# First batch's k projections and cross values in the first turn, second batch's products in the gaps of the output chain

**Profile.** The page is one execution under the profiler, slowest core; times in us unless marked ns, Lnnn a source line. Parts: engine busy times, 40 slices in busy tenths (PEclk is TensorE's granted clock), DMA queues, the critical chain, the costliest instruction groups (busy, mean ns, idle before and its releaser), DMA issues.

```text
span 1426.2 us, 21413 instructions
## 1 busy us (share of the span) xinstructions
PE 1186.0 (83%) x7586; PEld 499.4 (35%) x7586; DVE 899.1 (63%) x2359; ACT 902.2 (63%) x1023; POOL 436.8 (31%) x506
## 2 busy tenths in 40 slices
PE   5686789888898889978888888988899888889764
PEld 2343333424333343423334243333434233323213
DVE  4637554667566765667566676677656675646655
ACT  5452666685656857667566857578576675656661
POOL 6234113512344222522236122442225222300120
PEclk9797799999999999999999999999999999999896
DMA  5004476474837656475645747376654756688710
GB/s 173 1 1 77 127 170 174 113 205 119 195 108 166 177 131 163 127 174 152 172 115 127 203 124 186 117 151 188 136 161 127 172 138 169 187 197 239 265 58 16
DMA packets 104893, 206.84 MB, mean 145 GB/s; under 512 B 10384, under 2 KB 66320, under 8 KB 104784
## 3 DMA queue, kind: packets, MB, share of 16 engines
q1 hardware_dynamic: 103696, 201.51, 54.3%
q0 software_dynamic: 1088, 3.93, 0.7%
HBM read 184.43 MB, written 20.97 MB: 144 GB/s over the span
## 4 chain that ended last, share of the span: by engine, by line
PE 54%; DVE 22%; ACT 9%; issue 8%; DMA 5%; POOL 2%; SPq 1%; DVEq 0%; ACTq 0%; POOLq 0%
PE psM L1565 18%; PE psO L1723 11%; PE psM L1576 7%; PE psM L1636 6%; PE psS L1702 5%; ACT ex L833 4%; PE psO L1684 4%; PE psS L1669 3%; ACT ex L825 2%; DMA scratch<-stag 2%; DVE mask_t L1007 2%; DMA mask_t<-mask_dram 2%; DVE stag L1111 2%; DVE work L1057 1%; DVE stag L1130 1%
## 5 line engine op out<-in xcount | busy, mean ns | idle before, releaser
L833 ACT ACTIVATE ex<-psS 128x1024 f32<-128x1024 f32 x512 | 507.9, 1025 | 282.8 <-PE psS L1702 281.3
L1723 PE MATMUL psO<-ex,vals 128*17 128x512 f32 x2048 | 280.5, 620 | 19.2 <-issue 8.3
L694 POOL TENSOR_SCALAR_AFFINE_SELECT ex<-ex 128x256 f32<-128x256 f32 (+1 forms) x224 | 112.1, 516 | 506.2 <-ACT ex L825 505.6
L1702 PE MATMUL psS<-q_st,k_st 64*128 64x512 f16 x1024 | 197.4, 397 | 38.8 <-ACT ex L833 36.9
L1007 DVE SCALAR_TENSOR_TENSOR mask_t<-mask_t 128x512 f32<-128x512 f32 x236 | 167.8, 713 | 64.6 <-DMA mask_t<-mask_dram 64.3
L825 ACT ACTIVATE ex<-psS 128x1024 f32<-128x1024 f32 x160 | 162.6, 1022 | 5.7 <-PE psS L1669 5.5
L1702 PEld LDWEIGHTS psS<-q_st,k_st 64*128 64x128 f16 x1024 | 46.3, 93 | 294.6 <-ACT ex L833 152.9
L1130 DVE CAST stag<-psM 128x512 f16<-128x512 f32 x64 | 44.1, 690 | 143.2 <-PE psM L1636 143.2
L1576 PE MATMUL psM<-ident,stag 128*128 128x128 f16 x1024 | 79.0, 229 | 61.1 <-DVE stag L1115 26.6
L1669 PE MATMUL psS<-q_st,k_st 128*128 128x384 f16 (+3 forms) x512 | 99.2, 309 | 23.6 <-ACT ex L825 15.6
L906 ACT ACTIVATE k_st<-psM 128x1024 f16<-128x1024 f16 x64 | 66.0, 1031 | 82.5 <-PE psM L1576 81.7
(11 more groups left out here) (145 smaller groups left out, 1787.6 us busy)
## 6 DMA issues: line engine op xcount, KB each, us to landing
mask_t<-mask_dram SPq DMA_DIRECT2D x236, 512.0 KB, 4.9
scratch<-stag SPq DMA_DIRECT2D x64, 256.0 KB, 3.2
k_st<-scratch SPq DMA_DIRECT2D x128, 128.0 KB, 6.3
q_st<-scratch SPq DMA_DIRECT2D x128, 128.0 KB, 4.0
q_st<-mask_dram SPq DMA_DIRECT2D x10, 512.0 KB, 6.7
k_st<-mask_dram SPq DMA_DIRECT2D x10, 512.0 KB, 6.3
xT<-xT_dram SPq DMA_DIRECT2D x8, 512.0 KB, 7.7
x_tok<-x_dram SPq DMA_DIRECT2D x8, 512.0 KB, 6.0
```

Of the source, the lines that this page charges most:

```text
L694: nc.gpsimd.affine_select(out=view, in_=view, compare_op=ALU.is_ge, fill=0.0, base=0, pattern=[[0, view.shape[1]], [1, P]], channel_multip ...
L833: nc.scalar.activation(ex2(g), pair(b, 2, g)[:, :], ACT.Exp, scale=DH ** -0.5).then_inc(sem["exps2"], 1)
L1702: i = mm(pair(b, 2, n)[:, j * BANK:(j + 1) * BANK], k_st[rows, h, kb * P:(kb + 1) * P], q_st[rows, h, :], start=True, stop=True)
L1723: ins = mm(psO[cross_side(b, q)][32 * stream:32 * stream + VW, :], vals2[:, kb, 2 * q + hh, :], ex2(2 * i + hh)[:, j * BANK:(j + 1) * BANK ...
```

**Starting point.**

| | before |
|---|---|
| time, median of 3 | 1427.95 us |
| profiled execution, its time | 1427.81 us |
| profiled execution, its span | 1426.2 us |
| TensorE matmul busy | 1186.0 us (83%) |
| VectorE busy | 899.1 us (63%) |
| ScalarE busy | 902.2 us (63%) |
| GpSimd busy | 436.8 us (31%) |
| chain that ended last | PE 54%, DVE 22%, ACT 9%, issue 8%, DMA 5% |

**Task.**

```python
# x, ctx: (8, 512, 256); 16 heads; mask: (8, 16, 512, 512), all zero for these inputs
q_amp = softplus(x @ Wq_amp.T); k_amp = softplus(x @ Wk_amp.T)          # "amp" products
q_phi = pi * tanh(x @ Wq_phi.T); k_phi = pi * tanh(x @ Wk_phi.T)        # "phi" products
q_amp, k_amp = (a / sqrt(mean(a * a, -1) + eps) for a in (q_amp, k_amp))  # per head
scores = (q_amp*cos(q_phi) . k_amp*cos(k_phi) + q_amp*sin(q_phi) . k_amp*sin(k_phi)) / sqrt(16)
scores = where(tril, scores * exp(score_log_scale), -inf)
x1 = layernorm(x + (softmax(scores) @ (x @ Wv.T)) @ Wo.T)               # "v1", "wo1", "x1"
q = x1 @ W_q; k = ctx @ W_k; v = ctx @ W_v                              # "q2", "k2", "v2"
attn = softmax(q1 . k1 * SCALE + mask) - lam * softmax(q2 . k2 * SCALE + mask)
x2 = layernorm(x1 + (rms_norm(attn @ v) * 0.2) @ W_o)
out = layernorm(x2 + ffn_on_the_top_384_tokens(x2))
```

**Change tried.** New plan entries `K2_FIRST` and `V2_FIRST` let the batch in preparation (P) compute the first half of its k projections and cross values, and the first turn uses them for batch 0; its context is loaded among the first weights. The weights' reordering on ScalarE stands ahead of the amplitude normalisation, not behind the phases. In the second turn k projections and cross values are gone, and batch 1's amplitude and phase products, sums, trigonometry and splits stand in later slots.

```diff
--- before.py
+++ after.py
@@ -63,6 +63,8 @@
     K2_EARLY: dict = field(default_factory=lambda: {41: 0, 42: 1})
     Q2_EARLY: dict = field(default_factory=lambda: {45: 0, 51: 1})
     V2_EARLY: int = 38
+    K2_FIRST: dict = field(default_factory=dict)
+    V2_FIRST: int = -1
     AMP: dict = field(default_factory=lambda: each(26, 3))
     SUMS: dict = field(default_factory=lambda: each(28, 3))
     PHI: dict = field(default_factory=lambda: {27: 0, 30: 1, 33: 2, 36: 3})
@@ -113,13 +115,13 @@
 
 
 STEADY = Plan()
-ALONE = Plan(AMP=each(0, 1), SUMS=each(4, 1), PHI=each(4, 1), V1=(8, 9), RS_AT=8, TRIG_AT=8, ROTATE_AT=9, COS_AT=10,
-             SPLIT1_EARLY={11: 0, 12: 1, 14: 2, 16: 3}, T1_EARLY={13: 0, 15: 1, 17: 2, 18: 3})
-FILL = Plan(SELF_START=(0, 5, 14, 19), SPLIT1_LATE={1: 0, 3: 1, 10: 2, 11: 3}, T1_LATE=each(10, 1), LOAD_X=0, LOAD_CTX=2,
-            PHI={11: 0, 12: 1, 13: 2, 15: 3}, AMP={12: 0, 13: 1, 24: 2, 26: 3}, SUMS={14: 0, 16: 1, 27: 2, 28: 3},
-            V2_EARLY=25, K2_EARLY={30: 0, 31: 1}, ATT1_AT=28, WO1_AT=(29, 30), STATS1_AT=30, NORM1_AT=30, X1_AT=32, X1T_AT=33,
-            RS_AT=29, TRIG_AT=30, COS_AT=34, ROTATE_AT=32, Q2_EARLY={34: 0, 35: 1}, V1=(36, 37),
-            SPLIT1_EARLY=each(36, 2), T1_EARLY=each(38, 2))
+ALONE = Plan(AMP=each(0, 1), SUMS=each(4, 1), PHI=each(4, 1), K2_FIRST={8: 0, 9: 1}, V2_FIRST=10, V1=(10, 12), RS_AT=8, TRIG_AT=8,
+             ROTATE_AT=9, COS_AT=10, SPLIT1_EARLY={11: 0, 12: 1, 14: 2, 16: 3}, T1_EARLY={13: 0, 15: 1, 17: 2, 18: 3})
+FILL = Plan(SELF_START=(0, 5, 14, 19), SPLIT1_LATE={1: 0, 3: 1, 10: 2, 11: 3}, T1_LATE=each(10, 1), LOAD_X=0, LOAD_CTX=-1,
+            K2_EARLY={}, V2_EARLY=-1, AMP={25: 0, 27: 1, 28: 2, 30: 3}, SUMS={28: 0, 31: 1, 33: 2, 34: 3},
+            PHI={30: 0, 31: 1, 32: 2, 34: 3}, ATT1_AT=28, WO1_AT=(29, 30), STATS1_AT=30, NORM1_AT=30, X1_AT=32, X1T_AT=33,
+            Q2_EARLY={35: 0, 36: 1}, RS_AT=36, TRIG_AT=36, ROTATE_AT=37, COS_AT=38, V1=(37, 38),
+            SPLIT1_EARLY=each(39, 2), T1_EARLY=each(41, 2))
 PLANS = {FIRST_TURN: ALONE, FIRST_TURN + 1: FILL}
 PLANS[B - 1] = Plan(K2_LATE={1: 0, 4: 1}, Q2_LATE={6: 0, 8: 1}, V2_LATE=10, MEAN_AT=9, RMS_AT=11, ATT2_AT=15, WO2_AT=(18, 20),
                     STATS2_AT=20, NORM2_AT=21, ROUTE_AT=26, X2T_AT=28, SROW_AT=30, FFN_AT=32, GELU_AT=34,
@@ -164,10 +166,14 @@
         uses += [("A", ("wo1", at.WO1_AT.index(n)), [("y1", at.WO1_AT.index(n))])]
     if n in at.K2_EARLY:
         uses += [("A", ("k2", 0, at.K2_EARLY[n]), [("k2_split", at.K2_EARLY[n])])]
+    if n in at.K2_FIRST:
+        uses += [("P", ("k2", 0, at.K2_FIRST[n]), [("k2_split", at.K2_FIRST[n])])]
     if n in at.Q2_EARLY:
         uses += [("A", ("q2", 0, at.Q2_EARLY[n]), [("q2_split", at.Q2_EARLY[n])])]
     if n == at.V2_EARLY:
         uses += [("A", ("v2", 0), [("v2_sb", 0)])]
+    if n == at.V2_FIRST:
+        uses += [("P", ("v2", 0), [("v2_sb", 0)])]
     if n in at.AMP:
         uses += [("P", ("amp", at.AMP[n]), [("relu", at.AMP[n])])]
     if n in at.PHI:
@@ -585,6 +593,7 @@
             load(w_o1[:], chunks("WoT"), late_in)
             for i, name in enumerate(("xW_q", "xW_k")):
                 sp_.dma_start(w_new[i], chunks(name)).then_inc(w_in, 16)
+            load_ctx(Batch(0))
             load(w_v2[:], chunks("xW_v"), late_in)
             load(w_o2[:], chunks("xW_o"), late_in)
             load(w_ffn[:], chunks("w_block"), late_in)
@@ -602,6 +611,10 @@
                         stack2(A, "k2", 0, at.K2_EARLY[n - 2])
                     if A is not None and n - 2 in at.Q2_EARLY:
                         stack2(A, "q2", 0, at.Q2_EARLY[n - 2])
+                    if P_ is not None and n - 2 in at.K2_FIRST:
+                        stack2(P_, "k2", 0, at.K2_FIRST[n - 2])
+                    if P_ is not None and n in at.K2_FIRST:
+                        send2(P_, "k2", 0, at.K2_FIRST[n])
                     if X is not None and n in at.K2_LATE:
                         send2(X, "k2", 1, at.K2_LATE[n])
                     if X is not None and n in at.Q2_LATE:
@@ -801,7 +814,7 @@
 
             def order_weights():
                 act.wait_ge(w_in, 2 * 16)
-                for i, w in enumerate((w_q2, w_k2)):
+                for i, w in ((1, w_k2), (0, w_q2)):
                     for c in range(DC):
                         for half in range(2):
                             cols = slice(half * D, (half + 1) * D)
@@ -933,14 +946,16 @@
                         cross_values(X, 1)
                     if A is not None and n == at.V2_EARLY:
                         cross_values(A, 0)
+                    if P_ is not None and n == at.V2_FIRST:
+                        cross_values(P_, 0)
                     if P_ is not None and n in at.AMP:
                         log_part(P_, at.AMP[n])
                     if P_ is not None and n == at.RS_AT:
+                        if P_.n == 0:
+                            order_weights()
                         amplitude_rs(P_)
                     if P_ is not None and n == at.TRIG_AT:
                         phases(P_)
-                        if P_.n == 0:
-                            order_weights()
                     if turn is MAIN[1] and n == SLOTS - 2:
                         lambda_exps()
 
@@ -1335,6 +1350,8 @@
                         split2(X, "q2", 1, at.Q2_LATE[n])
                     if A is not None and n in at.K2_EARLY:
                         split2(A, "k2", 0, at.K2_EARLY[n])
+                    if P_ is not None and n in at.K2_FIRST:
+                        split2(P_, "k2", 0, at.K2_FIRST[n])
                     if A is not None and n in at.Q2_EARLY:
                         split2(A, "q2", 0, at.Q2_EARLY[n])
                     if P_ is not None and n in at.AMP:
@@ -1796,10 +1813,15 @@
                         out_project(A, "wo1", at.WO1_AT.index(n), att_T, w_o1)
                     if A is not None and n in at.K2_EARLY:
                         project2(A, "k2", 0, at.K2_EARLY[n])
+                    if P_ is not None and n in at.K2_FIRST:
+                        project2(P_, "k2", 0, at.K2_FIRST[n])
                     if A is not None and n in at.Q2_EARLY:
                         project2(A, "q2", 0, at.Q2_EARLY[n])
                     if A is not None and n == at.V2_EARLY:
                         cross_attention_values(A, 0)
+                    if P_ is not None and n == at.V2_FIRST:
+                        pe.wait_ge(late_in, 16 * N_LATE)
+                        cross_attention_values(P_, 0)
                     if P_ is not None and n in at.AMP:
                         amplitudes(P_, at.AMP[n])
                     if P_ is not None and n in at.PHI:
```

More of the change, by code:

```diff
@@ L192, in slot_jobs @@
         jobs += [("A", ("k2", 0, at.K2_EARLY[n]))]
+    if n in at.K2_FIRST:
+        jobs += [("P", ("k2", 0, at.K2_FIRST[n]))]
     if n in at.Q2_EARLY:
```

**Predicted.** Up to the first cross scores, one batch's chain of dependent steps was taken to bound the kernel, not any engine. Gains of 11.8, 1 and about 3 us, the rest even, summed to 16 us: 1412 us, range 1406 to 1420.

**After the run.** About level: a run takes 0.45% less time than it did.

The changed kernel took 1421.29 us (median of 9 runs, 1418.03 to 1423.89) beside 1427.95 us (median of 9, 1424.46 to 1429.63) for the kernel before: ratio 0.9955, 95% interval 0.9941 to 0.9968. In a second comparison the two took 1419.87 and 1427.51 us, ratio 0.9958 (0.9936 to 0.9979); two executions of the kernel before in the slow state (1467.25 and 5988.85 us) stand in its median, which is 1427.25 us without them, and not in the ratio.

A forecast was written before the change was run, and what follows sets the result against it.

The forecast's parts named there:

- the self attention scores that need them: Second turn: without the second batch's phase and amplitude products ahead, scores at about 73 instead of 84.66 us, 11.8 us won.
- the tail "even": Normed transposes to first cross scores, 31 us before: late trigonometry, rotation and splits partly overlap, giving 28 to 32 us.
- End of the self attention: Second turn, later scores to last back transposes: a phase product gone gives 1 us, amplitude and value products about 3.
- Output chain: Last back transposes to normed transposes: k products and splits leave, four amplitude and four phase products enter; even within 2 us.
- First turn: k projections and cross values fit TensorE's idle 30 to 40 us; a value copy after the cosines loses 0.7 us.
- The whole moves as a block: Whatever starts the first cross turn, at 155.00 us before, earlier should move the later turns as a block.

**Why the prediction was wrong.**

The main cause of the measured gain is what the prediction said: the second batch's phase and amplitude products no longer stand between the late stacked transposes and the self attention scores that need them. From the first self scores to these scores it took 32.35 us before and 20.23 after, 12.1 us less, where 11.8 were forecast. With these products moved and the k projections and cross values left in the second turn, this piece was 19.5 us; with the k projections and cross values moved alone it stayed at 32.7. The gain is 6.7 us instead of 16 because other pieces gave back, or never had, what the sum counted as won or as even.

- **The step that failed most: the tail "even".** The prediction took 28 to 32 us from the normed tokens' transposes to the first cross scores, as in the 31.4 us before. It took 36.06, 4.7 us more. Half of that step was seen, that the second batch's trigonometry, rotation (GpSimd's products with the sines and cosines) and splits into f16 parts start only here; their price was not added up. VectorE's cosines start 11.6 us into the tail instead of 8.0, and these 3.7 us are most of the 4.7. They wait for the last phase product, its sum and the trigonometry: the prediction had counted all four phase products into the stretch ahead of the tail, but the plan puts the last one behind the normed transposes. With this product, the sums and the trigonometry moved ahead by one or two slots, the tail was 33.5 us. The prediction also let the splits overlap GpSimd's rotation. They hardly do: VectorE's first split takes 8.0 us and ends 0.2 us after GpSimd's last product, and with the rotation cut to 16 columns it takes 1.8 us and the tail was 28.7 us. That price lies in both kernels (the first split took 6.3 us before); in the one after it is 1.8 us larger and stands behind the late start.
- **End of the self attention, mis-sized.** From the scores behind the late stacked transposes to the last back transposes 4 us were forecast to go, 1 between the scores and 3 ahead of the back transposes; measured were 1.6, of which 0.8 in each. The first amplitude product, placed just behind the last values, holds VectorE's copy of these values back in program order, a cost that the sum left out. With that product one slot later this piece fell from 17.08 to 14.83 us: 3.8 us of the 4 are then there.
- **Output chain: forecast even within 2 us, measured 0.75 us longer.** From the last back transposes to the normed tokens' transposes this held, as a balance: the norm fell from 4.34 to 1.37 us, as GpSimd's scaling no longer runs beside it, and the k products left, but three amplitude and three phase products stand in this stretch. With the k products kept there as well, the chain took 25.2 us; moving them to the first turn is what makes the filling bearable.
- **First turn: forecast 0.7 us lost, measured 1.1.** The sum of 16 us leaves this term out; with it the sum would be 15.1 us. Of the 1.1 us, 0.4 are there at the first phase product (16.99 us for 16.56), ahead of the moved products, and the profiles show the whole piece between 51.5 and 53.6 us, also with the same work in it. So the size is uncertain.
- **The whole moves as a block: held, nearly.** The first cross scores came 7.1 us earlier, the first feed-forward product 6.2 and 6.4 us in two profiles, the last batch's normed tokens 5.8 and 6.8, and the medians 6.7. Where only the second batch's products were moved less arrived: 3.9 us at the first cross scores and 1.3 in the medians, which don't separate. Why is open.

The sum with the measured pieces: 1.1 - 12.1 - 1.6 + 0.75 + 4.7 = -7.1 us.

**What to carry to other kernels.**

Work that is moved out of one critical chain into the gaps of the next one takes its own successors with it: follow its last consumer too, not only the chain that was freed. A filler on TensorE also puts its copies into VectorE's and ScalarE's program order, so look at which critical copy stands behind them; exchanging one pair of instructions shortened its stage by 2.2 us here, though the whole time didn't show it beyond the noise. And do not count VectorE and GpSimd as parallel on SBUF data without a row that shows both at once.

**What was not expected of the hardware.**

VectorE and GpSimd went turn by turn, one instruction each, for nearly 8 us: a copy of 0.28 us took 1.35 us, the length of one GpSimd product. A VectorE copy out of PSUM beside GpSimd kept its 0.69 us (the value copy at 122.29 us, beside GpSimd's scaling). The first split's seven instructions took 8.0 us, where the same seven took 1.8 us with GpSimd's products cut to 16 columns. GpSimd lost too: beside the cosines one of its products took 2.24 us, against 1.30 later.

Over the last 12 us ahead of the first cross scores TensorE's granted clock was 0.50, the lower of its two levels, after 14.4 us without a product: sixteen transposes took 1.89 us, where they had taken 1.07 in the self attention. The kernel before shows the same 1.89 us there, so this explains little of the longer tail: from the first split's transposes to the first cross scores it took 10.75 us before and 11.22 after.

Up to the first self scores the same order of work took 52.67 to 53.63 us in six profiles. Most of this scatter is there at the first phase product (16.11 to 17.06 us, with a granted clock of 1.00 from 7 to 17 us in all six). From 44 to 56 us the granted clock was 0.64 in five of them and 0.78 in the sixth, whose scores came at 52.87, so the clock alone doesn't explain the scatter.
